# Cross attention: every probability tile as byte pairs, every transpose at half size, GpSimd unpacks every tile

## The chip, the cores and the metric

The kernel runs on one NeuronCore of a Trainium2 chip. The metric is the time of one execution on the device in microseconds (us). Before the change three timed runs gave 3563.88, 3566.43 and 3567.78 us, so the median is 3566.43 us.

## The reference

The program is a two-layer decoder with six stages in a row: windowed self attention, cross attention, a GELU feed-forward layer, a state-space layer, linear attention and a mixture of experts. Each adds its result to x and normalises. x is 8 x 256 x 512 in float32, so there are 2048 tokens of 512 features. The change touches only the cross attention, which has 16 heads of 32 features and in which every one of the 2048 queries sees all 2048 keys:

```python
q = _fq_sym(q, axis=-1)          # rounded to whole numbers -127..127 times a scale
k = _fq_sym(k, axis=-1)
v = _fq_sym(v, axis=2)
attn = jnp.einsum('bhqd,bhkd->bhqk', q, k)
attn = jax.nn.softmax(attn.astype(jnp.float32), axis=-1)
attn = _fq_unsigned(attn, axis=-1)   # rounded to whole numbers 0..255, the row's maximum becomes 255
out = jnp.einsum('bhqk,bhkd->bhqd', attn, v)
```

Since the row maximum becomes 255, the rounded probability is round(255 * exp(score - row maximum)), a byte.

## The kernel before, in words

`cross_heads` (L807 to L1048) computes the heads. A tile is 128 queries of one head against all 2048 keys; there are 16 tiles (`TT`) in each of 16 heads, 256 in all. Everything is unrolled, and each engine runs its own list in the order written here, with semaphores between them.

- **TensorE** computes each tile's scores twice. `score_to_see` writes them for VectorE in three pieces (`look`, sizes 1024, 512 and 512 columns in an order that alternates), two tiles ahead (`AHEAD`); `score_to_use` writes them again for ScalarE in two halves of 1024 columns. Both are matmuls of 512 columns (L891), eight per tile. `values` (L915) multiplies the transposed probabilities by the head's values, 16 small matmuls per tile, four tiles late (`LAG`).
- **VectorE** takes the row maximum of the three pieces (L989). Once per head, after the looks of tile 5 of the next head, `finish` (L974, L975, L978) divides by the row sums.
- **GpSimd** joins the three maxima (L1029, tile `low`), turns them into the exponential's bias (L1033), and unpacks (L1015, tile `probT` from `pairs`). Before the change it unpacks on odd t only, tile t - 4. At t = 4 it also prepares the next head's scales and values (`stage_v`, L1001, L1005, L1006).
- **ScalarE** computes the exponential in two halves (L961) and writes whole numbers: 16-bit ones for even tiles, bytes for odd tiles. For odd tiles the columns are written in an order in which key i and key i + 128 of a block of 256 stand side by side as one 16-bit pair.
- **SyncE** issues the DMA transposes. An even tile is transposed as 128 x 2048 16-bit numbers straight into `probT` (L872). An odd tile is transposed as 128 x 1024 16-bit pairs into `pairs` (L878), and GpSimd splits the pairs. At t = 4 SyncE also issues six loads of the next head's queries and keys (L859, L861).

The rings `prob`, `probT`, `top`, `low` and `bias` have four buffers (`RING`). So VectorE may run at most four tiles ahead of GpSimd's bias, ScalarE waits for the transpose of the tile four earlier, and TensorE's `score_to_use` of tile t waits for ScalarE's exponentials of tile t - 1.

Of the kernel before, what the change touches and what calls it, by code (L numbers as in the profile page):

```python
# [14 lines left out]
I16 = mybir.dt.int16  # L15
U8 = mybir.dt.uint8
# [4 lines left out]
P = 128  # L21
B, S, D = 8, 256, 512
T = B * S
TT = T // P
# [9 lines left out]
ONE = 1  # L34
# [763 lines left out]
SLOTS = 3  # L798
RING = 4
LAG = 4  # L800
AHEAD = 2
KEYS = T // 2
LOOKS = 3
# [3 lines left out]
def cross_heads(nc, keep):  # L807

    with Phase(nc, "xh") as p:
# [2 lines left out]
        v_head = [p.sb(f"v_head{s}", [P, TT, HD], BF16) for s in range(SLOTS)]  # L812
        scale = [p.sb(f"scale{s}", [P, TT]) for s in range(SLOTS)]
        minus = [p.sb(f"minus{s}", [P, TT]) for s in range(SLOTS)]
        prob = [p.sb(f"prob{s}", [P, T], (I16, U8)[s % 2]) for s in range(RING)]
        pairs = {s: p.sb(f"pairs{s}", [P, TT // 2, P], I16) for s in range(1, RING, 2)}
        probT = [p.sb(f"probT{s}", [P, TT, P], I16) for s in range(RING)]
        top = [p.sb(f"top{s}", [P, LOOKS]) for s in range(RING)]
        low = [p.sb(f"low{s}", [P, 1]) for s in range(RING)]
# [5 lines left out]
        sc = [p.ps(f"sc{i}", [P, KEYS]) for i in (0, 1)]  # L825
# [15 lines left out]
            for h in range(H):  # L841
                body(h, h % SLOTS, h == 0, h == H - 1)

        def packed(h, t):

            return h * TT // 2 + t // 2

        def look(t, k):
            first = t % 2
            sizes = (2 * D, D, D) if first == 0 else (D, 2 * D, D)  # L850
# [2 lines left out]
        @block.sync  # L853
        def _(sp):
            def load(h, s):

                for a in range(3):
                    rows = slice(a * HD, (a + 1) * HD)
                    sp.dma_start(qT[s][rows, :], keep.qT.rearrange("(h r) t -> h r t", r=HD)[bass.ds(h, 1), :, :]  # L859
                                 .rearrange("h r t -> (h r) t")).then_inc(loaded[s], 16)  # L860
                    sp.dma_start(kT[s][rows, :], keep.kT[bass.ds(h, 1), rows, :].rearrange("h r t -> (h r) t"))\  # L861
                        .then_inc(loaded[s], 16)

            def body(h, s, first, last):
                for t in range(TT):
                    sp.wait_ge(exp_done, ONE + h * 2 * TT + 2 * t + 2)
                    sp.sem_inc(sp_waited, 1)
                    if t % 2 == 0:
                        if t >= RING or not first:
                            sp.wait_ge(tile_done, ONE + h * TT + t - RING + 1)  # L870
                        sp.sem_inc(sp_waited, 1)
                        sp.dma_start_transpose(probT[t % RING][:, :, :], prob[t % RING][:, :])\  # L872
                            .then_inc(turned[t % RING], 16)
                    else:
                        if t >= RING or not first:
                            sp.wait_ge(unpacked, ONE + packed(h, t) - RING // 2 + 1)
                        sp.sem_inc(sp_waited, 1)
                        sp.dma_start_transpose(pairs[t % RING][:, :, :], prob[t % RING][:, :].bitcast(I16))\  # L878
                            .then_inc(turned[t % RING], 16)
                    if t == LAG and not last:  # L880
                        load(h + 1, (s + 1) % SLOTS)

            load(0, 0)
            heads(sp, body)

        @block.tensor
        def _(pe):
            def score(out, s, t, at, n):

                for c in range(n // D):  # L890
                    ins = pe.matmul(out[:, c * D:(c + 1) * D], qT[s][:, t * P:(t + 1) * P],  # L891
                                    kT[s][:, at + c * D:at + (c + 1) * D], start=True, stop=True)
                return ins

            def score_to_see(h, s, t, k, fresh=False):
                out, at, n = look(t, k)
                if not fresh:
                    pe.wait_ge(seen_read, ONE + h * LOOKS * TT + LOOKS * t + k - 1)
                score(out, s, t, at, n).then_inc(seen_ready, 1)

            def score_to_use(h, s, t, half, fresh):
                if not fresh:
                    pe.wait_ge(exp_done, ONE + h * 2 * TT + 2 * t + half - 1)
                score(sc[half], s, t, half * KEYS, KEYS).then_inc(sc_ready, 1)

            def values(h, s, t):
                if t % 2 == 0:
                    pe.wait_ge(turned[t % RING], ONE + 16 * (h * LAPS + t // RING + 1))
                else:
                    pe.wait_ge(unpacked, ONE + packed(h, t) + 1)  # L910
                if t == 0:
                    pe.wait_ge(v_ready, ONE + 3 * h + 3)
                    pe.wait_ge(o_read, ONE + h)
                for b in range(TT):
                    ins = pe.matmul(o[:, t, :], probT[t % RING][:, b, :].bitcast(F16), v_head[s][:, b, :],  # L915
                                    start=(b == 0), stop=(b == TT - 1))
                ins.then_inc(tile_done, 1)

            def body(h, s, first, last):
                up = (s + 1) % SLOTS  # L920
                for t in range(TT):
                    def see(k):
                        if t + AHEAD < TT:
                            score_to_see(h, s, t + AHEAD, k)
                        elif not last:
                            score_to_see(h + 1, up, t + AHEAD - TT, k)

                    if t + AHEAD == TT and not last:
                        pe.wait_ge(loaded[up], ONE + (h + 1 - up) * 32 + 96)
                    score_to_use(h, s, t, 0, first and t == 0)  # L930
                    see(0)
                    score_to_use(h, s, t, 1, first and t == 0)
                    see(1)
                    if t >= LAG:
                        values(h, s, t - LAG)
                    elif not first:
                        values(h - 1, (s - 1) % SLOTS, TT + t - LAG)
                    see(2)

            pe.wait_ge(loaded[0], ONE + 96)  # L940
            for t in range(AHEAD):
                for k in range(LOOKS):
                    score_to_see(0, 0, t, k, LOOKS * t + k < 2)
            heads(pe, body)
            for t in range(TT - LAG, TT):
                values(H - 1, (H - 1) % SLOTS, t)

        @block.scalar
        def _(act):
            def body(h, s, first, last):  # L950
                for t in range(TT):
                    act.wait_ge(bias_ready, ONE + h * TT + t + 1)
                    if t >= RING or not first:
                        act.wait_ge(turned[t % RING], ONE + 16 * (h * LAPS + t // RING))
                    for half in (0, 1):
                        act.wait_ge(sc_ready, ONE + h * 2 * TT + 2 * t + half + 1)
                        out, scores = prob[t % RING][:, half * KEYS:(half + 1) * KEYS], sc[half][:, :]
                        if t % 2 == 1:
                            out = out.rearrange("p (b i two) -> p b two i", two=2, i=P)
                            scores = scores.rearrange("p (b two i) -> p b two i", two=2, i=P)  # L960
                        act.activation(out, scores, ACT.Exp,  # L961
                                       bias=bias[t % RING][:, :], scale=scale[s][:, t:t + 1],
                                       accum_out=total[s][:, half, t:t + 1]).then_inc(exp_done, 1)

            act.preload_act_table_set("exp_and_others")
            heads(act, body)
# [31 lines left out]
        def _(g):  # L998
# [9 lines left out]
            def unpack(h, t):  # L1008

                g.wait_ge(turned[t % RING], ONE + 16 * (h * LAPS + t // RING + 1))  # L1010
                g.sem_inc(waited, 1)
                if h > 0 or t >= RING:
                    g.wait_ge(tile_done, ONE + h * TT + t - RING + 1)
                    g.sem_inc(waited, 1)
                g.tensor_copy(probT[t % RING][:, :, :].rearrange("p (b two) q -> p b two q", two=2),  # L1015
                              pairs[t % RING][:, :, :].bitcast(U8).rearrange("p b (q two) -> p b two q", two=2))\
                    .then_inc(unpacked, 1)

            def body(h, s, first, last):
                g.wait_ge(v_ready, ONE + 3 * h + 3)  # L1020
                g.sem_inc(waited, 1)
                for t in range(TT):
                    g.wait_ge(seen_read, ONE + h * LOOKS * TT + LOOKS * (t + 1))
                    g.sem_inc(waited, 1)
                    if t >= RING or not first:
# [6 lines left out]
                    g.sem_inc(waited, 1)  # L1032
                    g.tensor_scalar(bias[t % RING][:, :], low[t % RING][:, :], minus[s][:, t:t + 1], LN255,  # L1033
                                    ALU.mult, ALU.add).then_inc(bias_ready, 1)
                    if t % 2 == 1:
                        if t >= RING:
                            unpack(h, t - RING)
                        elif not first:
                            unpack(h - 1, TT + t - RING)
                    if t == RING and not last:  # L1040
                        g.wait_ge(tile_done, ONE + h * TT)
                        g.sem_inc(waited, 1)
# [1 line left out]

            stage_v(0, 0)
            heads(g, body)
            for t in range(TT - RING + 1, TT, 2):
                unpack(H - 1, t)  # L1048


# [1407 lines left out]
```

## Time and profile before

| | value |
|---|---|
| median of the three runs | 3566.43 us |
| the profiled execution, its own time | 3573.85 us |
| its span | 3571.8 us |
| TensorE busy | 2959.8 us (83%) |
| VectorE busy | 2076.2 us (58%) |
| ScalarE busy | 1516.5 us (42%) |
| GpSimd busy | 1041.6 us (29%) |

The span is the time between the first and the last instruction of the profiled execution. Busy times of different engines overlap. The heads of the cross attention occupy about a fifth of the span, from 782 to 1485 us; there the shares differ from those of the whole.

### The profile page before, as it was taken

The page shows a single profiled execution, that of the slowest core. Times are in us where ns is not written, and L with a number is a line of the kernel's source. Part 1 is how long each engine was busy: PE and PEld are TensorE (multiplying, and loading weights), DVE is VectorE, ACT ScalarE, POOL GpSimd, SP SyncE. Part 2 cuts the span into 40 slices and gives each one's busy share as a digit, 9 for nine tenths or more (in the row PEclk, how much of TensorE's full clock was granted, in tenths as well). Part 3 has the DMA queues.
Part 4 walks back from the last instruction along what each step waited for, and adds up shares of the span by engine and source line. Part 5 has one row for each costly group of instructions (what it writes and reads, how often), then busy time and mean ns, then how long its engine had stood idle before and what let it go on. Part 6 is the DMA issues. An engine that isn't in the chain of part 4 may idle for free. (4 is left out here: it accounts for less than half of the span.)

```text
span 3571.8 us, 52221 instructions
## 1 busy us (share of the span) xinstructions
PE 2959.8 (83%) x19136; PEld 1920.6 (54%) x19136; DVE 2076.2 (58%) x2527; ACT 1516.5 (42%) x2887; POOL 1041.6 (29%) x945
## 2 busy tenths in 40 slices
PE   6888758868888888664999699999975799958998
PEld 4555435534444444333666477777753466646665
DVE  3666624459999999546111059999996123223444
ACT  2333301138899988512111166666561111103333
POOL 0000014425666656426000046555574000000000
PEclk9999879979999999887999899999986899979999
DMA  2101022229899999633000311111110201151000
GB/s 74 36 18 36 24 72 71 71 51 169 163 171 166 168 165 163 127 120 107 24 23 24 114 52 56 48 53 53 42 42 30 92 24 35 35 100 25 24 23 24
DMA packets 498028, 260.60 MB, mean 73 GB/s; under 512 B 412208, under 2 KB 449712, under 8 KB 496304
## 3 DMA queue, kind: packets, MB, share of 16 engines
q1 hardware_dynamic: 487552, 251.85, 29.7%
q0 software_dynamic: 10288, 6.29, 1.2%
q8 instruction: 112, 1.84, 0.2%
q14 instruction: 76, 0.62, 0.1%
HBM read 121.65 MB, written 33.69 MB: 43 GB/s over the span
## 5 line engine op out<-in xcount | busy, mean ns | idle before, releaser
L989 DVE TENSOR_REDUCE xh_top<-xh_seen 128x1 f32<-128x512 f32 (+1 forms) x768 | 632.0, 864 | 65.8 <-PE xh_seen L891 52.3
L961 ACT ACTIVATE xh_prob<-xh_sc,xh_bias,xh_scale 128x1024 int16<-128x1024 f32 (+1 forms) x512 | 610.0, 1201 | 81.5 <-PE xh_sc L891 81.2
L1813 POOL TENSOR_TENSOR ss_state<-ss_du,ss_b_all 128x1024 f32<-128x1024 f32 x128 | 364.3, 2851 | 280.1 <-PE ss_turned L1533 200.3
L891 PE MATMUL xh_seen<-xh_kT,xh_qT 96*128 96x512 bf16 x1024 | 357.5, 391 | 88.9 <-DVE xh_top L989 78.1
L1853 DVE TENSOR_TENSOR_SCAN ss_state<-ss_decay,ss_state 128x1024 f32<-128x1024 f32 x128 | 374.7, 2928 | 35.8 <-ACT ss_decay L1712 35.7
L891 PE MATMUL xh_sc<-xh_kT,xh_qT 96*128 96x512 bf16 x1024 | 312.9, 388 | 1.4 <-ACT xh_prob L961 1.3
L1015 POOL CAST xh_probT<-xh_pairs 128x2048 int16<-128x2048 uint8 x128 | 241.9, 1890 | 14.2 <-DMA xh_pairs<-xh_prob 4.7
L1540 PE MATMUL ss_bank<-ss_xc,ss_w_conv 128*128 128x256 f32 x1024 | 235.6, 386 | 0.7 <-ACT ss_xc L1724 0.7
L891 PEld LDWEIGHTS xh_seen<-xh_kT,xh_qT 96*128 96x128 bf16 x1024 | 89.9, 98 | 251.3 <-DVE xh_top L989 219.1
L1712 ACT ACTIVATE ss_decay<-ss_delta,ss_a 128x255 f32<-128x255 f32 x512 | 210.7, 496 | 25.6 <-DVE ss_state L1853 25.2
L1540 PEld LDWEIGHTS ss_bank<-ss_xc,ss_w_conv 128*128 128x128 f32 x1024 | 194.9, 194 | 28.2 <-ACT ss_xc L1724 1.1
L1281 PE MATMUL gf_hid_psum<-gf_xT,gf_w 128*128 128x256 f16 x1536 | 173.4, 276 | 41.8 <-DVE gf_w L1347 37.6
L1533 PE MATMUL ss_turned<-ss_ident,ss_state 128*128 128x128 f32 x1024 | 152.6, 295 | 65.1 <-DVE ss_acc L1864 63.2
L1281 PEld LDWEIGHTS gf_hid_psum<-gf_xT,gf_w 128*128 128x128 bf16 x1536 | 152.3, 99 | 63.4 <-issue 38.0
L915 PEld LDWEIGHTS xh_o<-xh_v_head,xh_probT 128*128 128x128 f16 x4096 | 135.3, 96 | 85.8 <-POOL xh_probT L1015 37.3
L1533 PEld LDWEIGHTS ss_turned<-ss_ident,ss_state 128*128 128x128 f32 x1024 | 128.0, 152 | 92.3 <-DVE ss_state L1853 59.6
L1864 DVE SCALAR_TENSOR_TENSOR ss_acc<-ss_turned,ss_c_t,ss_acc 128x512 f32<-128x512 f32 x256 | 176.4, 729 | 1.1 <-PE ss_turned L1533 1.1
L1353 DVE TENSOR_TENSOR gf_e<-gf_y_psum,gf_b 128x1024 f16<-128x1024 f32 x8 | 9.8, 1224 | 272.7 <-PE gf_y_psum L1294 272.7
L1294 PE MATMUL gf_y_psum<-gf_w,gf_hid 128*128 128x512 bf16 x768 | 167.1, 379 | 0.5 <-DVE gf_w L1347 0.5
L1029 POOL TENSOR_SCALAR xh_low<-xh_top 128x1 f32<-128x1 f32 x256 | 90.7, 354 | 225.5 <-DVE xh_top L989 224.3
L117 PE MATMUL ex_up<-ex_xeT,ex_w 128*128 128x256 bf16 x1024 | 125.3, 277 | 37.2 <-ACT ex_xeT L2319 25.1
L915 PE MATMUL xh_o<-xh_v_head,xh_probT 128*128 128x32 bf16 x4096 | 142.8, 177 | 14.8 <-DVE xa_o L978 8.1
(271 smaller groups left out, 4993.1 us busy)
## 6 DMA issues: line engine op xcount, KB each, us to landing
ss_b_all<-ss_states SPq DMA_DIRECT2D x8, 2048.0 KB, 7.2
xa_kT<-xp_kT SPq DMA_DIRECT2D x8, 768.0 KB, 6.2
xh_qT<-xa_qT SPq DMA_DIRECT2D x48, 128.0 KB, 3.1
xh_kT<-xa_kT SPq DMA_DIRECT2D x48, 128.0 KB, 3.2
sa_x<-in_x SPq DMA_DIRECT2D x8, 512.0 KB, 3.6
sa_y<-in_x SPq DMA_DIRECT2D x8, 512.0 KB, 4.5
x_after_self_attention<-sa_y_out SPq DMA_DIRECT2D x8, 512.0 KB, 3.0
xp_x<-x_after_self_attention SPq DMA_DIRECT2D x8, 512.0 KB, 6.8
```

The costliest lines, as they stand in the source:

```text
L891: ins = pe.matmul(out[:, c * D:(c + 1) * D], qT[s][:, t * P:(t + 1) * P], kT[s][:, at + c * D:at + (c + 1) * D], start=True, stop=True)
L915: ins = pe.matmul(o[:, t, :], probT[t % RING][:, b, :].bitcast(F16), v_head[s][:, b, :], start=(b == 0), stop=(b == TT - 1))
L961: act.activation(out, scores, ACT.Exp, bias=bias[t % RING][:, :], scale=scale[s][:, t:t + 1], accum_out=total[s][:, half, t:t + 1]).then_i ...
L989: ins = v.tensor_reduce(top[t % RING][:, k:k + 1], scores[:, 0:n], AX.X, ALU.max)\
L1015: g.tensor_copy(probT[t % RING][:, :, :].rearrange("p (b two) q -> p b two q", two=2), pairs[t % RING][:, :, :].bitcast(U8).rearrange("p b ...
L1281: ins = pe.matmul(hid_psum[m // 2 % 3][:, m % 2, :], w0[i][:, c, m * P:(m + 1) * P], xT[:, c, :], start=(c == 0 and i == 0), stop=(c == KD ...
L1533: ins = pe.transpose(turned[r][:, m * P:(m + 1) * P], state[k % RING][:, m, t * P:(t + 1) * P], ident[:, :])
L1540: ins = pe.matmul(out, w_conv[:, k, c, m * P:(m + 1) * P], xc[:, c, k:k + S], start=(k == 0 and c == 0), stop=(k == TAPS - 1 and c == KD - 1))
L1712: ins = act.activation(decay[k % RING][:, m, 1:], delta[s][:, m, 1:], ACT.Exp, scale=a[:, m, k:k + 1])
L1813: g.tensor_tensor(state[k % RING][:, :, :], du[s][:, :, :], spread(b_all[s][:, k, :], KD), ALU.mult)\
L1853: v.tensor_tensor_scan(flat(state[k % RING][:, :, :]), flat(decay[k % RING][:, :, :]), flat(state[k % RING][:, :, :]), 0.0, ALU.mult, ALU. ...
L1864: v.scalar_tensor_tensor(acc[s][:, t, :], turned[(k * TB + t) % BANKS][:, :], c_t[s][:, t, k:k + 1], acc[s][:, t, :], ALU.mult, ALU.add).t ...
```

## The change

Every tile is now treated as an odd one was. `prob` is of bytes in all four buffers, `pairs` exists for all four, ScalarE writes all tiles in the paired order, every transpose is one of 128 x 1024 16-bit pairs into `pairs`, and GpSimd unpacks every tile. It unpacks tile t - 3 after the bias of tile t (`UNPACK_LAG`), in place of tile t - 4 on odd t. TensorE's `values` always waits for `unpacked`; SyncE's transpose of tile t waits until tile t - 4 has been unpacked.

```diff
+UNPACK_LAG = 3
-        prob = [p.sb(f"prob{s}", [P, T], (I16, U8)[s % 2]) for s in range(RING)]
-        pairs = {s: p.sb(f"pairs{s}", [P, TT // 2, P], I16) for s in range(1, RING, 2)}
+        prob = [p.sb(f"prob{s}", [P, T], U8) for s in range(RING)]
+        pairs = [p.sb(f"pairs{s}", [P, TT // 2, P], I16) for s in range(RING)]
...
-                    if t % 2 == 0:
-                        if t >= RING or not first:
-                            sp.wait_ge(tile_done, ONE + h * TT + t - RING + 1)
-                        sp.sem_inc(sp_waited, 1)
-                        sp.dma_start_transpose(probT[t % RING][:, :, :], prob[t % RING][:, :])\
-                            .then_inc(turned[t % RING], 16)
-                    else:
-                        if t >= RING or not first:
-                            sp.wait_ge(unpacked, ONE + packed(h, t) - RING // 2 + 1)
-                        sp.sem_inc(sp_waited, 1)
-                        sp.dma_start_transpose(pairs[t % RING][:, :, :], prob[t % RING][:, :].bitcast(I16))\
-                            .then_inc(turned[t % RING], 16)
+                    if t >= RING or not first:
+                        sp.wait_ge(unpacked, ONE + h * TT + t - RING + 1)
+                    sp.sem_inc(sp_waited, 1)
+                    sp.dma_start_transpose(pairs[t % RING][:, :, :], prob[t % RING][:, :].bitcast(I16))\
+                        .then_inc(turned[t % RING], 16)
...
-                if t % 2 == 0:
-                    pe.wait_ge(turned[t % RING], ONE + 16 * (h * LAPS + t // RING + 1))
-                else:
-                    pe.wait_ge(unpacked, ONE + packed(h, t) + 1)
+                pe.wait_ge(unpacked, ONE + h * TT + t + 1)
...
-                        out, scores = prob[t % RING][:, half * KEYS:(half + 1) * KEYS], sc[half][:, :]
-                        if t % 2 == 1:
-                            out = out.rearrange("p (b i two) -> p b two i", two=2, i=P)
-                            scores = scores.rearrange("p (b two i) -> p b two i", two=2, i=P)
+                        out = prob[t % RING][:, half * KEYS:(half + 1) * KEYS].rearrange("p (b i two) -> p b two i", two=2, i=P)
+                        scores = sc[half][:, :].rearrange("p (b two i) -> p b two i", two=2, i=P)
...
-                    if t % 2 == 1:
-                        if t >= RING:
-                            unpack(h, t - RING)
-                        elif not first:
-                            unpack(h - 1, TT + t - RING)
+                    if t >= UNPACK_LAG:
+                        unpack(h, t - UNPACK_LAG)
+                    elif not first:
+                        unpack(h - 1, TT + t - UNPACK_LAG)
...
-            for t in range(TT - RING + 1, TT, 2):
+            for t in range(TT - UNPACK_LAG, TT):
                 unpack(H - 1, t)
```

## Rows read from the trace of the kernel before

**Rows 1.** Busy time by stretch: PE, PEld, DVE, ACT, POOL, then clock, DMA share, GB/s.
```profile
782.00:1474.00 692.00, 603.95 (x6048) 295.48 (x6048) 643.58 (x810) 618.70 (x1017) 408.66 (x681) 0.98 0.93 163
```

**Rows 2.** Groups by line, 782 to 1474: busy, mean ns | idle before, releaser.
```profile
L989 DVE TENSOR_REDUCE xh_top<-xh_seen 128x1 f32<-128x512 f32 x510 | 338.4, 684 | 6.3 <-PE xh_seen L891 5.0 <-issue 0.4
L989 DVE TENSOR_REDUCE xh_top<-xh_seen 128x1 f32<-128x1024 f32 x255 | 312.1, 1224 | 40.8 <-PE xh_seen L891 28.6
...
L961 ACT ACTIVATE xh_prob<-xh_sc,xh_bias,xh_scale 128x1024 int16<-128x1024 f32 x255 | 304.3, 1201 | 17.6 <-PE xh_sc L891 17.5
L961 ACT ACTIVATE xh_prob<-xh_sc,xh_bias,xh_scale 128x1024 uint8<-128x1024 f32 x254 | 303.9, 1202 | 63.8 <-PE xh_sc L891 63.7
L1015 POOL CAST xh_probT<-xh_pairs 128x2048 int16<-128x2048 uint8 x125 | 236.2, 1889 | 10.8 <-DMA xh_pairs<-xh_prob 2.4 <-PE xh_o L915 0.9
```

**Rows 3.** The timeline of VectorE, 1108 to 1119: start, us, instruction [idle before].
```profile
1108.00 5.04 DVE L989 TENSOR_REDUCE xh_top<-xh_seen 128x1 f32<-128x1024 f32 x6 [0.17 <-PE xh_seen L891]
1113.22 5.04 DVE L989 TENSOR_REDUCE xh_top<-xh_seen 128x1 f32<-128x1024 f32 x6 [0.17 <-PE xh_seen L891]
```

**Rows 4.** The timeline of GpSimd, 1108 to 1114, two tiles.
```profile
1108.14 0.35 POOL L1029 TENSOR_SCALAR xh_low<-xh_top 128x1 f32<-128x1 f32 x1 [1.80 <-DVE xh_top L989]
1108.70 0.27 POOL L1033 TENSOR_SCALAR xh_bias<-xh_low,xh_minus 128x1 f32<-128x1 f32 x1 [0.20 <-POOL xh_low L1029]
1109.03 1.89 POOL L1015 CAST xh_probT<-xh_pairs 128x2048 int16<-128x2048 uint8 x1
1110.90 0.35 POOL L1029 TENSOR_SCALAR xh_low<-xh_top 128x1 f32<-128x1 f32 x1
...
1113.35 0.35 POOL L1029 TENSOR_SCALAR xh_low<-xh_top 128x1 f32<-128x1 f32 x1 [1.63 <-DVE xh_top L989]
```

**Rows 5.** The waits between engines, GpSimd's longest, 782 to 1474.
```profile
POOL xh_low L1029 <- DVE xh_top L989: 224.3, 146, 8.3
```

**Rows 6.** The timeline of GpSimd, the first, eighth and last L1029.
```profile
782.04 0.37 POOL L1029 TENSOR_SCALAR xh_low<-xh_top 128x1 f32<-128x1 f32 x1 [8.30 <-DVE xh_top L989]
...
805.96 0.35 POOL L1029 TENSOR_SCALAR xh_low<-xh_top 128x1 f32<-128x1 f32 x1 [2.10 <-DVE xh_top L989]
...
1473.94 0.35 POOL L1029 TENSOR_SCALAR xh_low<-xh_top 128x1 f32<-128x1 f32 x1 [1.64 <-DVE xh_top L989]
```

**Rows 7.** The DMA view, 782 to 1474: the queue, then issues and us to landing.
```profile
q1 hardware_dynamic: 401258, 111.39, 92.3%
...
xh_probT<-xh_prob SPq DMA_TRANSPOSE x127, 4.4
xh_pairs<-xh_prob SPq DMA_TRANSPOSE x127, 3.2
```

**Rows 8.** The timeline of SyncE's queue, two transposes.
```profile
1111.41 2.90 SPq L872 DMA_TRANSPOSE xh_probT<-xh_prob  x1
1114.49 1.23 SPq L878 DMA_TRANSPOSE xh_pairs<-xh_prob  x1
```

**Rows 9.** The timeline of GpSimd, 1357 to 1360, a head's stage_v.
```profile
1358.24 0.26 POOL L1033 TENSOR_SCALAR xh_bias<-xh_low,xh_minus 128x1 f32<-128x1 f32 x1 [0.20 <-POOL xh_low L1029]
1358.57 0.20 POOL L1001 COPY xh_scale<-xa_q_scale 128x16 f32<-128x16 f32 x1
...
1359.90 0.37 POOL L1029 TENSOR_SCALAR xh_low<-xh_top 128x1 f32<-128x1 f32 x1
```

**Rows 10.** The timeline at the end of the last head.
```profile
1481.92 1.89 POOL L1015 CAST xh_probT<-xh_pairs 128x2048 int16<-128x2048 uint8 x1 [2.29 <-DMA xh_pairs<-xh_prob]
...
1484.59 0.69 DVE L978 TENSOR_TENSOR xa_o<-xh_o,xh_inv 128x512 f32<-128x512 f32 x1 [4.64 <-PE xh_o L915]
```

**Rows 11.** Busy time by stretch, 888 to 892, just after a head's `finish`.
```profile
888.00:892.00 4.00, 4.00 (x27) 1.71 (x25) 2.31 (x4) 2.49 (x4) 1.14 (x3) 0.60 0.98 153
```

**Rows 12.** The timeline of GpSimd, 889 to 894.
```profile
889.34 0.35 POOL L1029 TENSOR_SCALAR xh_low<-xh_top 128x1 f32<-128x1 f32 x1 [0.82 <-DVE xh_top L989]
...
893.45 0.35 POOL L1029 TENSOR_SCALAR xh_low<-xh_top 128x1 f32<-128x1 f32 x1 [3.30 <-DVE xh_top L989]
```

More of the change, by code:

```diff
@@ L842, in heads @@
                 body(h, h % SLOTS, h == 0, h == H - 1)
-        def packed(h, t):
-            return h * TT // 2 + t // 2
         def look(t, k):
```

## The prediction

> **What bounds the kernel now.** I read the busy times by stretch first, because the shares of the whole span hide the stage. From 782 to 1474 us VectorE is busy 643.6 of 692.0 us (93%), ScalarE 618.7, TensorE 604.0 and GpSimd only 408.7, at a DMA share of 0.93 [rows 1]. Two things are near full there: VectorE and the DMA engines. The groups by line give VectorE's work per tile: two looks of 684 ns and one of 1224 ns, 2.59 us [rows 2]. Its timeline shows six looks, so two tiles, in 5.04 us with 0.17 us of idle before the next six; from 1108.00 to 1113.22 that is 5.22 us or 2.61 us per tile [rows 3]. On GpSimd the rhythm is unequal: the tile with an unpack takes 1110.90 - 1108.14 = 2.76 us, the one without takes 1113.35 - 1110.90 = 2.45 us, of which 1.63 us are a wait for VectorE [rows 4]. Such waits sum to 224.3 us, 146 of them [rows 5]. So VectorE sets the pace over two tiles, and GpSimd is late in one and catches up in the next. The DMA is full, but GpSimd waits for transposes only 2.4 us in the stage [rows 2].
>
> The whole stage, from the first to the last L1029, is 1473.94 - 782.04 = 691.9 us for 255 intervals, 2.71 each [rows 6].
>
> **The change, part by part.** Removed: 128 transposes of full size. In their place are 128 of half the size. Half-size ones land in 3.2 us where the full ones take 4.4 [rows 7], and hold SyncE's queue 1.23 us in place of 2.90 in the pair shown [rows 8]. If work goes with bytes, a pair of tiles needs two units in place of three, so the DMA share would fall from 0.93 to about 0.62. I cost this at nothing: no engine on the path waits for it. The waits listed for VectorE and ScalarE are for TensorE [rows 2], and none is for a DMA.
>
> ScalarE: the even tiles' exponentials now write bytes in the paired order. The two forms already lie side by side, 1201 and 1202 ns [rows 2], so nothing changes.
>
> TensorE: the same matmuls. `values` waits for the unpack of every tile, which has its own place below.
>
> GpSimd: 128 more unpacks of 1.89 us [rows 2], 242 us. Its present waits for VectorE are 224.3 us [rows 5], so they cannot all be hidden. The measured tile says the same more exactly. The interval of 2.76 us [rows 4] is L1029, a wait of 0.20, L1033 and the unpack, with every semaphore step between them, and the next L1029 starts as the unpack ends with no wait. In the new kernel every tile has this list, so GpSimd needs 2.76 us per tile against VectorE's 2.61, and becomes the bound. Nothing beside it hides its cost any more, so `stage_v` comes on top. From its first instruction to the next L1029 is 1359.90 - 1358.57 = 1.33 us without a wait [rows 9]. VectorE's `finish` moves under GpSimd's pace and costs nothing.
>
> A page's figure would price the unpack otherwise: by the Trainium skill, "GPSIMD Engine Reference", section 3.1, an elementwise body of few operations takes 1.03 cycles per element, at 1.2 GHz an estimate of 1.76 us for 2048 elements, and the tile would be 2.63 us. The trace does not agree: the instruction takes 1.89 us, and that is used.
>
> Is there time for the other engines around the loop? Take L1029 of tile t-1 as zero. Its bias is ready at 0.83, the exponentials end near 0.83 + 2 x 1.2 = 3.3, TensorE then has the second half of the scores, the second look, 16 small matmuls and the third look, and VectorE the last two looks, 1.9 us at most. I estimate some 6.5 us until `low` of tile t + 2 could start. It is due at 3 x 2.76 = 8.3 us. Likewise the unpack of tile t: bias, 2.4 us of exponentials and a wait of some 0.4, 3.2 us to landing [rows 7] is about 6 us, and the unpack follows after 3 x 2.76 = 8.3 us. Both loops have about 2 us to spare, so no wait is added in the steady state. Behind SyncE's six loads of the next head, at t = 4, the following tile is itself late by the 1.33 us of `stage_v`. A transpose held up by them would hold the unpack, and behind it on GpSimd the next L1029 and bias, for which ScalarE waits.
>
> **The sum.** The first seven intervals are set by TensorE at half clock and take 805.96 - 782.04 = 23.9 us [rows 6]. They are 3.4 us each on average, so the early unpacks fit and I keep them. Then 248 intervals of 2.76 are 684.5, and `stage_v` in 14 heads (the first head's lies in those seven) is 14 x 1.33 = 18.6. Together 727.0 against 691.9, so +35.1 us. I add 4 for waits that the clean interval lacks: GpSimd's waits for DMA and TensorE before the unpack were 2.4 and 0.9 us [rows 2], and a few dips of the clock (below) will not be absorbed. The end of the last head: the last unpack started at 1481.92 after a wait for its transpose [rows 10]. Now ScalarE has no backlog there and SyncE's queue is shorter, while three unpacks in a row (5.7 us) follow the last bias; I take 1 us off. The change is +38 us: 3573.85 becomes 3612 for a profiled execution. The profiled run stands 7.4 us above the median, so for the median 3566.43 + 38 = 3604.5 us.
>
> Bounds of what the trace does not show: the added waits are between 0 and 30 us (upper end: all 15 heads lose 1.35 us to a slow tile, 20 us, and 10 us of waits for transposes at the loads), and the tail between -3 and +2. That gives +32 to +67.
>
> **The rivals.**
> *The clock.* At 888 to 892 TensorE's granted clock is 0.60 on average, between 1.2 and 2.4 GHz, and TensorE is busy 4.00 of 4.00 us [rows 11]. The interval there is 893.45 - 889.34 = 4.11 us, with 3.30 us of waiting for VectorE [rows 12], which itself waited for TensorE. It came after a head's `finish` had left TensorE idle. Now `stage_v` stretches one tile per head to 2.76 + 1.33 = 4.09 us, with less matmul work per microsecond than anywhere in the stage before, and the steady tile is 6% longer too. If the clock then stays low for three tiles in each of 15 heads, that is 45 x (4.11 - 2.76) = 61 us more: 3665 us. Against it: the mean clock of the stage is 0.98 [rows 1], and one slow tile fits in the loop's 2 us. By the Trainium skill, "TensorE: Matmul & The Clock Gate", Part 1, the half clock is the default state and only a busy TensorE releases it, which speaks against a change that spreads the matmuls out.
>
> *The lag.* Unpacking three tiles late in place of four could make GpSimd wait for the transpose. If my 6 us is short by more than 2, it waits in every tile; 0.3 us per tile is 74 us more, 3679 us. Against it: four tiles late it waited for the DMA only 2.4 us in all, with the queue 93% full, and it will be emptier.
>
> *Not slower.* The full DMA engines could be what makes the unpack 1.89 us long, since it reads and writes the same memory. With fewer bytes moving it would shorten. The point that decides: (691.9 - 23.9 - 18.6) / 248 = 2.62 us per tile, so an unpack under 1.75 us. At 1.6 us GpSimd needs 2.47 per tile and VectorE bounds again at 2.61: 23.9 + 248 x 2.61 plus a `finish` of about 0.9 in 14 heads is 684, -8 us or 3558 us. Against it: the last unpack, with almost nothing left to transpose, still takes 1.89 us [rows 10], as the mean does [rows 2].
>
> **Chances.** The forecast (GpSimd bound, +25 to +74) 0.81; the clock 0.08; the lag 0.05; not slower 0.06, half of it faster and half within 0.2%. A difference of 0.2% (7 us) is about what can be told from none. Faster 0.03, same 0.03, slower 0.94. The range reaches from 3592 (+26, below the lower bound for a somewhat shorter list on GpSimd) to 3640 (+74), which leaves out the two slow rivals, the case of not slower, and little else.
>
> **What would show it.** GpSimd busy above 90% of the stage; L1029 almost without waits for VectorE; intervals of 2.76 us in even and odd tiles alike, and 4.1 us once per head; the unpack still 1.89 us, 256 times; VectorE with about 0.15 us idle per tile, waiting for TensorE or for L1033; a DMA share near 0.6. I am wrong if GpSimd waits for transposes (lag), if intervals of 4.1 us come in runs with a low granted clock (clock), or if the unpack is shorter (not slower).

## The result

The changed kernel takes 3606.44 us (median of 4 runs, 3600.67 to 3609.26) against 3565.15 us before; the ratio is 1.0113 with a 95% interval of 1.0095 to 1.0130, so it is 34 to 46 us slower. The forecast was 3604.5 us.

The profiled execution took 3609.26 us with a span of 3606.8 us, 35.0 us more than before. GpSimd's timeline holds nearly all of it. These are its first and last L1014 (which was L1029), and a piece from the second head between them:

```profile
782.77 0.37 POOL L1014 TENSOR_SCALAR xh_low<-xh_top 128x1 f32<-128x1 f32 x1 [8.02 <-DVE xh_top L974]
...
886.17 0.35 POOL L1014 TENSOR_SCALAR xh_low<-xh_top 128x1 f32<-128x1 f32 x1
886.73 0.27 POOL L1018 TENSOR_SCALAR xh_bias<-xh_low,xh_minus 128x1 f32<-128x1 f32 x1 [0.20 <-POOL xh_low L1014]
887.06 1.89 POOL L1000 CAST xh_probT<-xh_pairs 128x2048 int16<-128x2048 uint8 x1
888.94 0.35 POOL L1014 TENSOR_SCALAR xh_low<-xh_top 128x1 f32<-128x1 f32 x1
889.49 0.27 POOL L1018 TENSOR_SCALAR xh_bias<-xh_low,xh_minus 128x1 f32<-128x1 f32 x1 [0.20 <-POOL xh_low L1014]
889.82 1.89 POOL L1000 CAST xh_probT<-xh_pairs 128x2048 int16<-128x2048 uint8 x1
891.65 0.20 POOL L986 COPY xh_scale<-xa_q_scale 128x16 f32<-128x16 f32 x1
...
892.87 0.37 POOL L1014 TENSOR_SCALAR xh_low<-xh_top 128x1 f32<-128x1 f32 x1
...
1510.49 0.35 POOL L1014 TENSOR_SCALAR xh_low<-xh_top 128x1 f32<-128x1 f32 x1
```

The stage is 1510.49 - 782.77 = 727.7 us against 691.9 [rows 6]. The normal interval is 888.94 - 886.17 = 2.77 us, even and odd tiles alike, where it was 2.76 and 2.45 in turn [rows 4]. Once per head, with `stage_v`, it is 892.87 - 888.94 = 3.93 us. After the first seven intervals only the 14 with `stage_v` and 9 others are over 2.9 us.

Busy times for the stretch of the heads, in the order PE, PEld, DVE, ACT, POOL, then granted clock, DMA share and GB/s, and the groups by line that carry it:

```profile
783.00:1510.00 727.00, 630.39 (x6056) 285.94 (x6055) 642.63 (x810) 631.53 (x1019) 645.17 (x807) 0.98 0.62 109
```

```profile
L946 ACT ACTIVATE xh_prob<-xh_sc,xh_bias,xh_scale 128x1024 uint8<-128x1024 f32 x510 | 610.2, 1202 | 103.7 <-POOL xh_bias L1018 84.1 <-PE xh_sc L881 19.5
L1000 POOL CAST xh_probT<-xh_pairs 128x2048 int16<-128x2048 uint8 x252 | 476.1, 1889 | 17.5 <-issue 1.2 <-DMA xh_pairs<-xh_prob 0.9
...
L1014 POOL TENSOR_SCALAR xh_low<-xh_top 128x1 f32<-128x1 f32 x255 | 90.4, 354 | 17.2 <-DVE xh_top L974 17.1
```

GpSimd is busy 645.2 of 727.0 us (89%; the rest is mostly the 0.20 us between L1014 and L1018), where it was busy 408.7 of 692.0 [rows 1]. Its waits for VectorE fell from 224.3 us [rows 5] to 17.1, all of them in the first eight tiles. The wait moved to the other side: ScalarE now waits 84.1 us for GpSimd's bias, which the groups of before do not list at all [rows 2]. VectorE does the same work (642.6 us against 643.6) over a longer time. The DMA share fell from 0.93 to 0.62, and hardly anybody had been waiting for it.

### The profile page after: what moved, and what is told of

The parts are those of the page before. It is cut to its first block and busy times, and to the rows that moved or that the text cites. A ratio compares the mean times of both kernels' runs of the same rounds, so it can differ in the third digit from the quotient of the medians.

```text
span 3606.8 us, 52603 instructions
## 1 busy us (share of the span) xinstructions
PE 2986.8 (83%) x19136; PEld 1911.1 (53%) x19136; DVE 2074.9 (58%) x2527; ACT 1528.8 (42%) x2887; POOL 1280.8 (36%) x1073
## 3 DMA queue, kind: packets, MB, share of 16 engines
q1 hardware_dynamic: 356480, 218.30, 24.1%
## 5 line engine op out<-in xcount | busy, mean ns | idle before, releaser
L946 ACT ACTIVATE xh_prob<-xh_sc,xh_bias,xh_scale 128x1024 uint8<-128x1024 f32 x512 | 612.6, 1202 | 103.9 <-POOL xh_bias L1018 84.4
L1000 POOL CAST xh_probT<-xh_pairs 128x2048 int16<-128x2048 uint8 x256 | 483.6, 1889 | 18.4 <-issue 1.2
L881 PEld LDWEIGHTS xh_sc<-xh_kT,xh_qT 96*128 96x128 bf16 x1024 | 77.4, 99 | 151.7 <-ACT xh_prob L946 119.7
```

The source lines that it names most:

```text
L946: act.activation(out, scores, ACT.Exp, bias=bias[t % RING][:, :], scale=scale[s][:, t:t + 1], accum_out=total[s][:, half, t:t + 1]).then_i ...
```

## The experiments

All ratios are to runs of the kernel before on the same chip. The runs come from three chips, on which the kernel before has medians of 3567.05, 3567.01 and 3567.84 us, so times are also compared across them. Each run has one trace. A dip is a stretch after the start of the stage (the first seven intervals) in which TensorE's granted clock is at 0.50, the lower of its two levels. The diffs are excerpts. The questions were: is it GpSimd's list alone, are the transposes really worth nothing, and how near is the loop to its other limits?

**half_dma and all_unpacks: one half of the change each.** The first keeps GpSimd's list of before and halves all transposes; the values of the even tiles are left out:

```diff
-        prob = [p.sb(f"prob{s}", [P, T], (I16, U8)[s % 2]) for s in range(RING)]
+        prob = [p.sb(f"prob{s}", [P, T], U8) for s in range(RING)]
...
-                        sp.dma_start_transpose(probT[t % RING][:, :, :], prob[t % RING][:, :])\
+                        sp.dma_start_transpose(pairs[t % RING][:, :, :], prob[t % RING][:, :].bitcast(I16))\
```

> The kernel before, with every transpose at half size and every tile written as byte pairs, but GpSimd still unpacks odd tiles only; the even tiles' probT holds zeros, so their values are left out of the result. GpSimd's list is that of before. Theory A (GpSimd's list of 2.76 us per tile is the whole cost, the transposes are worth nothing): as before, 3565 us within 5, stage of 692 us between the first and last L1029-type instruction, DMA share near 0.62. Rival B (the full DMA engines were a brake that the change released, hidden by the unpacks): faster than before by 10 us or more. Rival C (the pair path itself, transposes and strided writes, costs the 36 us): 3600.

Measured: 3564.68 us, ratio 0.9994 (0.9984 to 1.0003), DMA share 0.64. Theory A holds: the saved transposes are worth 6 us at most. The stage in its one profile is 683.6 us, 8.3 shorter. Of these 3.2 lie in the first seven intervals, where TensorE's clock rose a little earlier, and most of the rest in the dips: the trace of before has four, each after a `finish`, and this one has one. What such a dip costs there is seen in the second head, where the two intervals after `finish` are 3.60 and 4.11 us [rows 12] in place of the 3.42 and 2.62 of a head without one.

The second keeps the transposes of before and gives GpSimd the list of the changed kernel:

```diff
...
+                    else:
+                        g.wait_ge(spared, ONE + 1 + packed(h, t))
+                        g.sem_inc(waited, 1)
+                        g.tensor_copy(spare_out[:, :, :].rearrange("p (b two) q -> p b two q", two=2),
+                                      spare_in[:, :, :].bitcast(U8).rearrange("p b (q two) -> p b two q", two=2))\
+                            .then_inc(spared, 1)
```

> The kernel before, with its full-size transposes for even tiles, plus on every even t a second unpack of the same shape on GpSimd between two spare buffers that nothing else touches (its first wait is for the unpack before it). Theory A: GpSimd becomes the bound as in the changed kernel, 2.76 us per tile in even and odd tiles and 3.94 once per head; stage near 728 us, time 3606 within 6, although the DMA share stays at about 0.88. Rival B (the added unpacks cost less than the new order of waits: a chain through pairs and unpack of every tile): below 3585, since no even tile here waits for an unpack. The clock rival: runs of 4.1 us intervals.

Measured: 3615.21 us, ratio 1.0130 (1.0114 to 1.0147). The loss is there without any change in the transposes. It is even larger, by 6 us by the ratios and 9 by the medians. The intervals of the two ratios overlap, but its shortest execution, 3612.78 us, is longer than the longest of the changed kernel, 3609.26. The stage is 742.9 us against 727.7, in a trace of its longest execution. The intervals of the tiles are 2.77 and 3.94 us as expected, and in most heads one or two after `finish` are 3.1 to 4.3 us, with twelve dips. That was not in theory A; it is the clock rival, in part.

**stage_dve and stage_dve10: `stage_v` on VectorE.**

```diff
...
+                    if t == LAG + 1 and not last:
+                        v.wait_ge(tile_done, ONE + h * TT)
+                        stage_v(h + 1, (s + 1) % SLOTS)
...
-                    if t == RING and not last:
-                        g.wait_ge(tile_done, ONE + h * TT)
-                        g.sem_inc(waited, 1)
-                        stage_v(h + 1, (s + 1) % SLOTS)
```

> The changed kernel with stage_v (three small instructions per head) moved from GpSimd to VectorE, after finish. Theory A: GpSimd's list alone sets the pace and VectorE has the room (about 0.17 us per tile idle, 2.7 per head, of which finish takes some 0.8): the interval of 3.94 us goes back to 2.76, 14 x 1.18 = 16.5 us less than the changed kernel, about 3590 us. Rival (the stretched tile hides a wait or a lag elsewhere, so GpSimd would wait there anyway): less than 6 us gained. If VectorE has no room: the intervals of the two tiles after finish grow beyond 2.76.

Measured: 3615.30 us, ratio 1.0131 (1.0114 to 1.0148), with a stage of 738.4 us. It was to be 16 us faster than the changed kernel and is 6 to 9 us slower. The expectation failed, and its timeline says where:

```profile
933.73 0.17 DVE L967 TENSOR_TENSOR xh_both<-xh_total 128x16 f32<-128x16 f32 x1
933.93 1.89 POOL L1003 CAST xh_probT<-xh_pairs 128x2048 int16<-128x2048 uint8 x1
933.93 0.25 DVE L968 RECIPROCAL xh_inv<-xh_both 128x16 f32<-128x16 f32 x1
...
934.22 0.69 DVE L971 TENSOR_TENSOR xa_o<-xh_o,xh_inv 128x512 f32<-128x512 f32 x1
934.83 1.02 DVE L957 COPY xh_scale<-xa_q_scale 128x16 f32<-128x16 f32 x1
...
937.48 0.61 PE L881 MATMUL xh_seen<-xh_kT,xh_qT 96*128 96x512 bf16 x1 [1.88 <-DVE xh_top L982]
```

```profile
939.00:943.25 4.25, 4.25 (x26) 1.74 (x25) 2.51 (x3) 2.84 (x5) 2.51 (x4) 0.50 0.85 202
```

Two things are to be seen. A copy of 16 numbers per partition takes 1.02 us, and it ends (935.85) just after GpSimd's unpack (935.82). And the burst on VectorE, with no look in it from 933.7 to 936.2, leaves TensorE idle for 1.88 us, after which its granted clock is 0.50 through the next tile. The three intervals from 935.80 are 3.33, 4.12 and 3.23 us. It is so in all 14 heads that have this burst: each has a gap of 1.88 us or more and a dip. The 1.18 us per head saved on GpSimd were paid back with more.

> The changed kernel with stage_v on VectorE after the looks of tile 10, so apart from finish, which stays after tile 5. The run with both after tile 5 lost 9 us to the changed kernel; its trace shows TensorE idle for 1.88 us after them, then a granted clock of 0.50 and intervals of 3.3, 4.1 and 3.2 us. Theory A (a burst of VectorE work is absorbed only up to what the ring holds, about 1 us; above it TensorE idles and its clock falls): finish and stage_v apart are each absorbed, intervals of 2.76 to 3.1 us throughout, hardly one of 4.1; about 14 us less than the changed kernel, 3592 us. Rival (VectorE has no room for stage_v at all, wherever it stands): 3605 to 3615, with long intervals after tile 10.

Measured: 3604.09 us, ratio 1.0102 (1.0083 to 1.0121), the same as the changed kernel. Apart from `finish`, half of the heads absorb `stage_v` and half don't; four intervals of over 4.05 us are left, and ten dips. The maxima show why the burst theory was only half of it: the three small instructions take 0.18, 0.20 and 0.29 us in the median, but up to 0.91, 1.89 and 1.99 us, and in three heads `finish` has a first instruction of 1.66 to 1.83 us in place of 0.16.

**lag2 and lag4: when GpSimd unpacks.** One constant, `UNPACK_LAG = 2` or `4`.

> The changed kernel with UNPACK_LAG = 2: GpSimd unpacks tile t - 2 after the bias of tile t. From the end of a bias to the landing of that tile's transpose the changed kernel's trace gives 5.9 us (bias ends 1362.22, transpose issued 1364.88, 3.1 to 3.3 us to landing). Two intervals must hold that, so 3.0 us per tile: about 0.22 x 248 = 55 us more than the changed kernel, 3660 us, with GpSimd waiting for DMA before the unpack. If the path is shorter than 5.5 us (the lag rival never had a ground): 3606, no change. If waits pile up through the ring (SyncE, ScalarE): over 3700.

Measured: 3689.71 us, ratio 1.0340 (1.0322 to 1.0357), 83 us over the changed kernel where 55 were expected. The waits of GpSimd for other engines:

```profile
POOL xh_probT L1000 <- DMA xh_pairs<-xh_prob: 78.7, 83, 2.9
```

So the path from a bias to a landed transpose is real, and in a third of the tiles it is longer than two intervals of GpSimd's list (5.5 us). At a lag of three the changed kernel clears it: there the same wait is 0.9 us. The expectation had 3.0 us in every tile. The stage is 1593.63 - 778.70 = 814.9 us for 255 intervals, 3.20 each, but their median is 2.82: about half are under 2.9 us and the others reach 5.5. The granted clock of the stage is 0.92 against 0.98, which the expectation had left out; how much of the missing 28 us is the clock's no run separates.

> The changed kernel with UNPACK_LAG = 4. GpSimd then unpacks tile t - 4 in the same iteration in which TensorE multiplies it, after its second look. Theory A (list length alone): the same 3606 us. Theory B (also what stands around the list counts: here TensorE waits in order for the unpack, its last look and VectorE come late): TensorE waits for the unpack in every tile, and where finish comes too it idles long enough for the clock to fall, as in the run with spare unpacks (one stretch of 3.5 to 4.3 us in most heads): 3610 to 3630 us.

Measured: 3622.12 us, ratio 1.0162 (1.0146 to 1.0177), some 16 us over the changed kernel. Theory B's time came true, which made its reason look right too. But the timeline of the tenth `finish` shows something else beside it:

```profile
1262.77 1.89 POOL L1000 CAST xh_probT<-xh_pairs 128x2048 int16<-128x2048 uint8 x1
1263.38 1.30 DVE L959 TENSOR_TENSOR xh_both<-xh_total 128x16 f32<-128x16 f32 x1
1264.60 0.21 POOL L986 COPY xh_scale<-xa_q_scale 128x16 f32<-128x16 f32 x1
1264.72 0.25 DVE L960 RECIPROCAL xh_inv<-xh_both 128x16 f32<-128x16 f32 x1
...
1265.00 0.69 DVE L963 TENSOR_TENSOR xa_o<-xh_o,xh_inv 128x512 f32<-128x512 f32 x1
...
1265.84 0.55 PE L902 MATMUL xh_o<-xh_v_head,xh_probT 128*128 128x32 bf16 x16 [1.60 <-POOL xh_v_head L991]
```

```profile
1268.00:1272.00 4.00, 3.80 (x28) 1.52 (x27) 2.46 (x4) 3.04 (x5) 3.12 (x4) 0.68 0.95 213
```

The last line is the busy view of the four microseconds after it, with a granted clock of 0.68. The sum of 2 x 16 numbers takes 1.30 us and ends at 1264.68, right after the unpack at 1264.66. TensorE's `values` for tile 0 of a head waits for the division of the head before, which ends at 1265.69; its line names a copy of `stage_v`, which happened to end at 1265.84 and which TensorE needs only a head later. So a held sum makes TensorE's gap 1.60 us, where it is 0.53 after a short one. The next four intervals from 1265.82 are 2.79, 3.78, 2.77 and 2.76 us.

The hold alone is not what costs. The ninth `finish` of the same run has the same hold and the same gap, but the clock stays at full speed (the last line is again a busy view), and the intervals from 1220.17 are 2.79, 2.76, 2.77 and 2.76 us:

```profile
1217.73 1.30 DVE L959 TENSOR_TENSOR xh_both<-xh_total 128x16 f32<-128x16 f32 x1
...
1220.20 0.55 PE L902 MATMUL xh_o<-xh_v_head,xh_probT 128*128 128x32 bf16 x16 [1.60 <-POOL xh_v_head L991]
```

```profile
1222.50:1226.50 4.00, 3.62 (x44) 1.73 (x44) 3.73 (x5) 4.00 (x7) 3.54 (x6) 1.00 0.91 203
```

A dip follows in 11 of the 15 heads. Only in the last head, which has no tile with `stage_v` around it, does the hold alone cost something: one interval of 3.69 us. In the changed kernel the sum falls into the gap of GpSimd before an unpack, by 0.04 us:

```profile
1253.17 0.27 POOL L1018 TENSOR_SCALAR xh_bias<-xh_low,xh_minus 128x1 f32<-128x1 f32 x1 [0.20 <-POOL xh_low L1014]
1253.50 1.89 POOL L1000 CAST xh_probT<-xh_pairs 128x2048 int16<-128x2048 uint8 x1
```

```profile
1253.30 0.16 DVE L959 TENSOR_TENSOR xh_both<-xh_total 128x16 f32<-128x16 f32 x1
```

**cast14: an unpack of 7/8.** The last two of the 16 key blocks are not unpacked.

> The changed kernel with 14 of the 16 key blocks of a tile unpacked; the last two blocks of probT hold zeros, so their part of the values is left out. The unpack falls to 7/8, about 1.66 us, and GpSimd's tile from 2.76 to 2.53 us, under VectorE's 2.61. Theory A: VectorE bounds again, the intervals average 2.6 to 2.65 and the time goes back to that of before within 8 us, 3560 to 3573 us. Rival (the loss comes from every tile passing through pairs and unpack, whatever its length): above 3590.

Measured: 3592.27 us, ratio 1.0082 (1.0065 to 1.0099). The unpack takes 1.68 us, GpSimd's interval falls to 2.55, below VectorE's 2.61, and yet it is still 25 us slower than before (29 by the ratio). Six intervals after the first seven are over 4.05 us, the trace has eleven dips, and the sum takes 0.88 us in the median.

**The same with a sum that reads one input.** The new theory: an unpack holds a VectorE instruction that has two inputs in SBUF until the unpack ends; `finish` grows from 1.1 to some 2.3 us, TensorE idles and its clock falls. The edit takes away the second input, by another instruction that gives the same sums, and nothing else:

```diff
-                chain(v.tensor_tensor(both[:, :], total[s][:, 0, :], total[s][:, 1, :], ALU.add))
+                chain(v.tensor_reduce(both[:, :], total[s][:, :, :].rearrange("p a t -> p t a"), AX.X, ALU.add))
```

> The run lag4 with the row sums taken by a TENSOR_REDUCE over the two halves (one input from SBUF) in place of a TENSOR_TENSOR of two. In lag4 that instruction took 1303 ns in the median and ended when GpSimd's unpack ended; in the changed kernel, where it falls between two unpacks, 164 ns. Theory A (GpSimd's unpack holds a VectorE instruction with two SBUF inputs until it ends; the stretched burst idles TensorE and its clock falls): the sums take under 0.3 us in every head, the 3.6 to 4.0 us intervals go, about 12 us less than lag4, 3610 us. Theory B (lag4 is slow because TensorE waits for the unpack inside its list): the sums get short and the time stays at 3622.

Measured: 3606.06 us, ratio 1.0104 (1.0089 to 1.0120), 16 us less than lag4. One line of the tile's view, of lag4 and then of this run (count: shortest/median/longest in ns, first and last start):

```profile
L959 DVE TENSOR_TENSOR xh_both<-xh_total x16: 934/1303/1482, 843.9 to 1527.6; 128x16 f32<-128x16 f32 x16
```

```profile
L959 DVE TENSOR_REDUCE xh_both<-xh_total x16: 174/176/189, 838.3 to 1509.5; 128x16 f32<-128x32 f32 x16
```

TensorE still waits for the unpack in nearly every tile, so theory B of lag4 falls as the cause of its 16 us: that wait is covered. In its timeline the sum lies in the midst of an unpack (1248.88 in one that runs from 1248.27 to 1250.16) and takes 0.18 us. The trace has no dip, where lag4 had eleven. The executions that were only timed agree: the mean granted clock of the whole program is 0.915 or 0.916 in the four of lag4 and 0.922 to 0.924 in the four of this run.

> The run all_unpacks with the same edit (its sums took 1304 ns in the median). Theory A (the hold is what it had over the changed kernel): about 3606 us, that of the changed kernel, with full-size transposes and a DMA share of 0.86, stage near 730 us. Rival (the full DMA engines cost the 9 us once GpSimd is the bound): 3615 as before.

Measured: 3604.71 us, ratio 1.0101 (1.0086 to 1.0117), that of the changed kernel, at a DMA share of 0.87. The stage is 725.3 us.

```profile
783.00:1507.00 724.00, 593.50 (x6053) 290.04 (x6051) 653.28 (x809) 631.27 (x1018) 646.83 (x806) 0.99 0.87 156
```

This trace has no dip either. With the hold out of the way, GpSimd's list gives the whole loss whatever the transposes do.

> The run cast14 (14 of 16 blocks unpacked, values of the last two left out) with the same edit (its sums took 881 ns in the median). Theory A (hold only): the clock dips after finish go, 3575 us or less. Theory B (two engines near balance, GpSimd 2.55 and 3.72 once per head against VectorE 2.6 and 1.1 once per head, and waits for transposes, since three intervals are now only 7.65 us): part of the loss over before stays, 3578 to 3590 us, with GpSimd waiting for DMA some 20 us as in cast14.

Measured: 3571.86 us, ratio 1.0013 (1.0003 to 1.0023); the stage is 693.8 us. So some 21 of the 25 us that cast14 was over before were the hold and the dips of the clock behind it. No interval after the seventh is over 4.05 us, but theory A is not the whole of it: six dips are left, and GpSimd waits 15.1 us for transposes, as theory B had it. Which of the two the remaining 4 us are is not shown.

**split_finish and split_finish_one: a faster kernel.** The kernel before, with the sums and the reciprocal after tile 3 and only the division after tile 5:

```diff
...
+                    if t == LAG - 1 and not first:
+                        sums(h - 1, (s - 1) % SLOTS)
                     if t == LAG + 1 and not first:
                         finish(h - 1, (s - 1) % SLOTS)
```

> The kernel before with the row sums and their reciprocal (0.5 us on VectorE) after tile 3 and the division after tile 5, in place of all of it after tile 5. VectorE's work is the same. Theory A (the burst lets TensorE idle and the clock fall in 4 of 15 heads, 1.5 us each): 0 to 8 us less than before, intervals of 3.42 after finish fall to about 3.1, those of 4.1 go. Rival (only the sum of VectorE's work counts): no change, 3566.

Measured: 3557.54 us, ratio 0.9977 (0.9968 to 0.9986), 5 to 11 us faster than before. The stage is 679.3 us in place of 691.9, of which 3.2 lie again in the start. Intervals after `finish` went from 3.42 to 2.92 us, and no dip is left of the four. Something new appears in their place: in some heads the intervals of tiles 9 and 11 are 3.0 to 4.1 us at the full clock, because GpSimd waits for a transpose. These waits are 11.9 us in the stage, at a DMA share of 0.95, where they were 2.4. At the faster pace the full DMA begins to count.

> The run split_finish (the kernel before with sums after tile 3 and the division after tile 5) with the same edit. The sums there took 166 ns in 15 of 16 heads, so theory A (hold) expects no more than 1 to 2 us from the last head: 3556 us, same as split_finish. If it were slower, a TENSOR_REDUCE of 16 x 2 costs more than the sum it replaces.

Measured: 3559.97 us, ratio 0.9978 (0.9969 to 0.9987), the same as split_finish, as expected. So the gain comes from where the sums stand and not from their form.

## Why the prediction was right, and what in it was not

- **GpSimd becomes the bound at 2.76 us per tile.** Right: 2.75 to 2.77 in nearly all tiles, an unpack of 1889 ns 256 times. A whole instruction list, timed once in the old trace from one L1029 to the next with no wait in it [rows 4], carried over to all tiles. The busy time would have misled: 354 + 265 + 1889 = 2.51 us is less than VectorE's 2.59. It did mislead one of the signs: GpSimd was to be busy above 90% of the stage and is so for 89%, since 2.51 of 2.76 us is 91% at the most.
- **The sum for the stage.** 727.0 us forecast and 4 more for waits; 727.7 measured. Two terms were too large. `stage_v` takes 3.93 - 2.76 = 1.17 us and not 1.33 [rows 9], so 14 of them are 16.4 us and not 18.6, and the tile with it is 3.93 us and not 4.1. The waits are 727.7 - 24.1 (the first seven intervals) - 684.5 - 16.4 = 2.7 us. The span grew by 35.0 us where 38 were forecast; the medians differ by 41, with an interval that holds both. That the median came within 2 us of the forecast is in part luck. The profiled execution of before stood 7.4 us above its median and that of the changed kernel 2.8, which made up for the two terms.
- **The end of the last head.** -1 forecast; from the last L1014 to the end of the last division it is 1521.09 (the division starts at 1520.40 and takes 0.69) - 1510.49 = 10.60 us against 1485.28 - 1473.94 = 11.34 [rows 6, 10], so -0.7.
- **The transposes cost nothing and their saving is worth nothing.** Right within the 6 us that half_dma leaves: the waits that a transpose ended were 2.4 us of the stage [rows 2]. The share of 0.62 came out as worked out from bytes.
- **The loops have about 2 us to spare.** The size holds for the lag: two intervals (5.5 us) are too short in a third of the tiles, three suffice. As a statement on bursts it was wrong. Moving 1.2 us of work from the bound engine to one with room per head did not pay, since room per head is not room in a row, and one of the three instructions was held by an unpack besides.
- **"`finish` moves under GpSimd's pace and costs nothing."** The outcome was right and the reasoning had a hole. It costs nothing only because the sum happens to start 0.2 us ahead of an unpack, in 15 of 16 heads. With another lag, a shorter unpack or spare unpacks it starts inside one, takes 0.5 to 1.5 us, and costs 6 to 21 us, nearly all by way of the clock.
- **The clock rival.** Its first half came and its price did not. The changed kernel's trace has three dips, and each begins near the end of a tile that `stage_v` stretches, as the rival had it. In the second head the interval from 892.87 to 895.65 is run at the lower level, with TensorE busy all of it:

```profile
892.87:895.65 2.78, 2.78 (x21) 1.17 (x20) 1.17 (x3) 1.91 (x3) 2.52 (x4) 0.51 0.75 141
```

  Yet it lasts 2.78 us like the others, and so does the next: "one slow tile fits in the loop's 2 us" came true. Where the loop had less slack a dip did cost: in the kernel before each of the four made the two intervals after `finish` together 1.4 to 1.7 us longer, and in lag4, behind a held `finish`, it made one of 3.78 us. The stretched tile alone does not bring a dip: lag4_one and all_unpacks_one have the same tiles and none.
- **The rival "not slower" and its deciding point.** An unpack under 1.75 us was to bring back the old time. At 1.68 us the time came back to +25 us with the held sum and +4 with the one-input sum. So the point was about right without the hold, which the rival did not have. It also put the time of an unpack of 1.6 us at -8 us, where the one-input run with 1.68 us is at +4. What makes up these 12 us is open; that run has `stage_v` on top of GpSimd's list (3.72 us once per head), waits for transposes and dips.

## What to carry to other kernels

Before giving work to an engine that looks idle, take from its timeline the interval of one whole iteration that has that work and no wait, and compare it with the pace of the present bound; busy shares leave out the gaps between dependent instructions. A nearly full resource for which nobody waits (here the DMA at 93%) gives next to nothing back when it is relieved, until something else makes the loop faster. When a variant is slower than its sum, look for one instruction that is far longer in its maximum than in its median.

## What the runs showed of the hardware

- A VectorE TENSOR_TENSOR of 128x16 with both inputs in SBUF takes 0.16 us when no unpack runs on GpSimd, and when one runs it ends with it, 0.02 us later (1264.68 and 1264.66 in lag4), for up to 1.83 us in all (stage_dve10). A TENSOR_REDUCE with one input takes 0.18 us inside an unpack, and the division, with one of its two inputs in PSUM, 0.69 us as everywhere (934.22 in stage_dve). The first copy of `stage_v` on VectorE is held in the same way (16 columns in 1.02 us), though it has one input. The looks, which read PSUM, are not: none takes over 1.23 us in any run. By the Trainium skill, "SBUF — State Buffer", section "Who interferes with whom", the port pair that VectorE and GpSimd share is an exclusive lock, taken by VectorE for two SBUF inputs or a 2-port mode, and the loser blocks until the other's instruction is done; a reduce on trn2 never takes it. The runs agree, and in both directions. In stage_dve10 an unpack that starts together with a copy on VectorE takes 2.03 us in place of 1.89:

```profile
1136.80 0.28 DVE L961 COPY xh_v_head<-xa_v_int 128x512 bf16<-128x512 bf16 x1
1136.80 2.03 POOL L1003 CAST xh_probT<-xh_pairs 128x2048 int16<-128x2048 uint8 x1
```

- The unpack costs 1889 ns for 2048 elements and 1676 for 1792, so 0.83 ns per element and some 0.19 us around them.
- A 128 x 1024 transpose of 16-bit pairs lands in 3.1 us at a DMA share of 0.62 and in 3.2 us at 0.93 [rows 7]; the full engines hardly slowed it.
- Of the gaps around `finish`, the longer ones were followed by a dip more often. After a `finish` with a gap of 0.53 us (once 0.68) one came in 4 of 15 heads before and in 3 of 15 in the changed kernel, after one of about 1.6 us in 11 of 15 (lag4), and after a gap of 1.88 us or more in 14 of 14 (stage_dve). The same gap at the same place in the list brings a dip in some heads and not in others, and which of them it will be stays open: lag4_one has a gap of 0.9 to 1.3 us around `stage_v` in 14 heads and no dip. At the lower level an interval can be 4.1 us in place of 2.77, or no longer at all, by what slack the loop had left.
